# Late batches modulated on VectorE and projected beside the first scans, and the last four states summed one by one

## What was changed

- Batches 4 to 7 are modulated by VectorE (one two-scalar operation that reads PSUM) instead of ScalarE, and all batches get the convolution from TensorE's weights; the additions on VectorE go.
- The projections and SiLUs of batches 4 to 7 leave the prelude. They come in three visits at places of steps 0 and 1: TensorE projects three (the last time two) tiles, and ScalarE takes their SiLU and then loads the table for Exp and Ln again.
- The first decays come after the prelude's last VectorE modulation. Step sizes 1 to 3 are made in step 0, and 4 to 7 one in each of steps 1 to 4.
- GpSimd does five pair additions instead of six, folds the pair, and adds states 12 to 15 singly.
- The tables of places are set anew for steps 0, 1, 2 and the rest. In the tail, the gate product comes behind the last expert tile of the batch before. The loads of w1 and of the transposed x go ahead of the last load of x.
- Widths and indices go through a list of units; each unit here is one whole batch, so they are as before.

```diff
-ADDS = GROUPS - 2
+ADDS = GROUPS - 3
+SINGLES = 2 * PAIR
...
-AT = {"c": 31, "combine": 3, "o": 6, "x2": 7, "cen": 9, "sq": 8, "var": 11, "rstd": 10, "xn2": 14, "h2": 14,
-      "gate": 15, "mask": 18, "second": 20, "tile": 20, "relu": 19, "late_tile": 1, "late_relu": 1, "dt": 21,
-      "dt_abs": 19, "dt_exp": 21, "dt_relu": 22, "dt_ln": 26, "dt_sum": 30, "u": 9, "u_copy": 24, "scale": 15}
-B_GROUPS = ((1, 2, 3, 4), (5, 6, 7))
-B_AT = {0: (0, 2, 5), 1: (1, 12, 14)}
-FIRST_DT_AT = {1: 0, 2: 7, 3: 16, 4: 21, 5: 26}
-MULT_AT = {0: 22, 1: 0, 2: 0, 3: 0, 4: 11, 5: 19, 6: 11, 7: 22}
-ADD_AT = {1: 10, 2: 10, 3: 19, 4: 21, 5: 27, 6: 31}
+STEADY = {'c': 31, 'combine': 2, 'o': 6, 'x2': 7, 'cen': 9, 'sq': 8, 'var': 11, 'rstd': 10, 'xn2': 14, 'h2': 14, 'gate': 15, 'mask': 18, 'second': 20, 'tile': 20, 'relu': 19, 'late_tile': 1, 'late_relu': 1, 'u': 9, 'u_copy': 22, 'scale': 15}
+MULT_STEADY = {0: 22, 1: 0, 2: 0, 3: 0, 4: 11, 5: 19, 6: 13, 7: 22}
+ADD_STEADY = {1: 10, 2: 12, 3: 18, 4: 21, 5: 25, 6: 26, 12: 28, 13: 30, 14: 31}
+AT_0 = {'c': 27, 'u': 11, 'u_copy': 24}
+AT_1 = {'c': 31, 'combine': 4, 'o': 8, 'x2': 7, 'cen': 9, 'sq': 8, 'var': 17, 'rstd': 13, 'xn2': 12, 'h2': 14, 'gate': 19, 'mask': 17, 'second': 20, 'tile': 19, 'relu': 18, 'late_tile': 0, 'late_relu': 4, 'u': 15, 'u_copy': 21, 'scale': 11}
+AT_2 = {'c': 31, 'combine': 3, 'o': 7, 'x2': 7, 'cen': 8, 'sq': 8, 'var': 10, 'rstd': 10, 'xn2': 15, 'h2': 15, 'gate': 15, 'mask': 18, 'second': 18, 'tile': 20, 'relu': 19, 'late_tile': 1, 'late_relu': 1, 'u': 8, 'u_copy': 23, 'scale': 18}
+MULT_0 = {0: 21, 1: 0, 2: 0, 3: 2, 4: 12, 5: 19, 6: 6, 7: 25}
+MULT_1 = {0: 21, 1: 0, 2: 0, 3: 5, 4: 11, 5: 14, 6: 12, 7: 22}
+ADD_0 = {1: 10, 2: 17, 3: 18, 4: 23, 5: 23, 6: 25, 12: 27, 13: 31, 14: 31}
+ADD_1 = {1: 6, 2: 13, 3: 20, 4: 20, 5: 24, 6: 24, 12: 28, 13: 30, 14: 30}
+EARLY = [6, 6, 6, 6, 6, 6, 6]
+LEAD = [2, 2, 2, 2, 2, 2, 2, 2]
+B_AT = {0: (0, 8, 11), 1: (1, 13, 17)}
+DT_AT = {1: (0, 0, 0, 0, 3, 2, 4), 2: (0, 13, 15, 15, 17, 16, 19), 3: (0, 18, 20, 22, 23, 23, 25), 4: (1, 20, 21, 22, 22, 25, 27), 5: (2, 21, 22, 22, 23, 26, 29), 6: (3, 21, 21, 22, 23, 27, 30), 7: (4, 22, 22, 23, 23, 26, 31)}
+TAIL = {'o': 2, 'cen': 3, 'var': 4, 'gate': 6, 'sq': 2, 'rstd': 4, 'h2': 5}
+VISITS = [(0, 5, 6, ('x4', 'x5', 'z4')), (0, 16, 26, ('z5', 'x6', 'z6')), (1, 2, 3, ('x7', 'z7'))]
+B_GROUPS = ((1, 2, 3), (4, 5, 6, 7))
+AT = [AT_0, AT_1, AT_2] + [STEADY] * 5
+MULT_AT = [MULT_0, MULT_1] + [MULT_STEADY] * 6
+ADD_AT = [ADD_0, ADD_1] + [ADD_STEADY] * 6
...
             load_x(0)
             load_x(1)
+            load_x(2)
             load(ident_sb[:], ident, ld_ident)
-            load_x(2)
             load(wlow_sb[:], wlow, ld_wlow)
             load_x(3)
+            load(w1_sb[:], w1, ld_w1)
+            load(x_res[:], xT, ld_xT)
             load_x(4)
-            load(x_res[:], xT, ld_xT)
-            load(w1_sb[:], w1, ld_w1)
             load(w2_sb[:], w2, ld_w2)
             store_b(0, 1, 0)
...
+            def taps_of(b, out):
+                h1 = seq(h1_all, b)
+                nc.tensor.matmul(out, w_taps[:, 1], h1, start=True, stop=False)
+                nc.tensor.matmul(out[:, 1:T], w_taps[:, 0], h1[:, 0:T - 1], start=False, stop=False)
+                return nc.tensor.matmul(out[:, 0:T - 1], w_taps[:, 2], h1[:, 1:T], start=False, stop=True)
...
             transposes(1)
             project_z(0)
             project_x(1)
+            project_z(1)
             transposes(2)
-            project_z(1)
             first_b()
             transposes(3)
             project_x(2)
+            project_x(3)
             project_z(2)
+            project_z(3)
+            transposes(4)
             first_dt()
-            transposes(4)
-            project_z(3)
             transposes(5)
-            project_x(3)
-            project_z(4)
             transposes(6)
-            project_x(4)
             transposes(7)
-            project_x(5)
-            project_z(5)
-            project_x(6)
-            project_x(7)
-            project_z(6)
-            project_z(7)
-            pe.wait_ge(ld_w1, 16)
-            pe.wait_ge(ld_w2, 16)
-            pe.wait_ge(gate_set, 1)
...
+            def late_projections(v):
+                step, place, _, items = VISITS[v]
+                if v == 0:
+                    wait_late(pe, -1, 0)
+                else:
+                    wait_late(pe, *VISITS[v - 1][0:2])
+                for k, item in enumerate(items):
+                    what, b = item[0], int(item[1])
+                    if k == 2:
+                        pe.wait_ge(b_copied, 1 + sum(at[0:2] < (step, place) for at in B_AT.values()))
+                    wait_h1(pe, b)
+                    out = late_bank(k)
+                    if what == "x":
+                        taps_of(b, out).then_inc(late_mm, 1)
+                    else:
+                        nc.tensor.matmul(out, w_z, seq(h1_all, b), start=True, stop=True).then_inc(late_mm, 1)
...
-                expert_tile(f, EARLY_TILES)
-                expert_tile(f, EARLY_TILES + 1)
-                out_projection(j)
-                expert_tile(f, EARLY_TILES + 2)
-                centre2(j)
-                expert_tile(f, EARLY_TILES + 3)
-                variance2(j)
-                for t in range(EARLY_TILES + 4, TILES - 1):
-                    expert_tile(f, t)
-                gate(j)
-                expert_tile(f, TILES - 1)
+                for k in range(TILES - EARLY[f] + 1):
+                    if k == TAIL["o"]:
+                        out_projection(j)
+                    if k == TAIL["cen"]:
+                        centre2(j)
+                    if k == TAIL["var"]:
+                        variance2(j)
+                    if k == TAIL["gate"]:
+                        gate(j)
+                    if EARLY[f] + k < TILES:
+                        expert_tile(f, EARLY[f] + k)
                 for t in range(TILES):
                     expert_tile(j, t)
...
             def modulate(b):
                 act.wait_ge(xnt_mm, b + 1)
                 nc.scalar.activation(seq(h1_all, b), bank[:, b % XN_BANKS, :], ACT.Identity, bias=mod[:, 0, b:b + 1],
-                                     scale=mod[:, 1, b:b + 1]).then_inc(h1_done, 1)
...
-            def middle_tap(b):
-                act.wait_ge(xc_mm, b + 1)
-                nc.scalar.activation(seq(conv_all, b), xc_bank(b), ACT.Copy,
-                                     scale=col("conv", 1)).then_inc(conv_mid, 1)
...
+            def late_silus(v):
+                first = sum(len(VISITS[k][3]) for k in range(v))
+                for k, item in enumerate(VISITS[v][3]):
+                    what, b = item[0], int(item[1])
+                    act.wait_ge(late_mm, first + k + 1)
+                    if what == "x":
+                        nc.scalar.activation(seq(xs_all, b), late_bank(k), ACT.Silu).then_inc(xs_done, 1)
+                    else:
+                        nc.scalar.activation(seq(zs_all, b), late_bank(k), ACT.Silu).then_inc(zs_done, 1)
+                nc.scalar.preload_act_table_set("natural_log_exp_and_others")
 
             def copy_b(n, projected, rows, stores):
...
-            silu_x(0)
+            silu_xc(0)
             modulate(1)
+            silu_xc(1)
             silu_z(0)
             modulate(2)
-            silu_x(1)
+            modulate(3)
+            silu_xc(2)
+            silu_z(1)
+            silu_xc(3)
             copy_b(0, prep[0:B_ROWS], B_ROWS, 0)
-            silu_z(1)
-            silu_x(2)
-            modulate(3)
             silu_z(2)
+            silu_z(3)
             first_step_size()
-            modulate(4)
-            modulate(5)
-            silu_x(3)
-            silu_z(3)
-            middle_tap(4)
-            modulate(6)
-            middle_tap(5)
-            modulate(7)
-            silu_x(4)
-            silu_z(4)
-            silu_z(5)
-            middle_tap(6)
-            silu_x(5)
-            middle_tap(7)
-            silu_z(6)
             copy_u(0)
-            silu_z(7)
-            silu_x(6)
-            silu_x(7)
-            nc.scalar.preload_act_table_set("natural_log_exp_and_others")
             act.wait_ge(a_ready, 1)
-            decay(0)
-            decay(1)
+            act.wait_ge(h1_dve, BATCH - READY)
 
...
-            def convolve(b):
-                xc, out = xc_bank(b), seq(conv_all, b)
-                dve.wait_ge(conv_mid, b - PE_TAPS + 1)
-                nc.vector.scalar_tensor_tensor(out[:, 1:T], xc[:, 0:T - 1], col("conv", 0), out[:, 1:T],
-                                               ALU.mult, ALU.add).then_inc(conv_done, 1)
-                dve.wait_ge(conv_done, 2 * (b - PE_TAPS) + 1)
-                nc.vector.scalar_tensor_tensor(out[:, 0:T - 1], xc[:, 1:T], col("conv", 2), out[:, 0:T - 1],
-                                               ALU.mult, ALU.add).then_inc(conv_done, 1)
+            def modulate(b):
+                dve.wait_ge(mod_done, 2)
```

(110 more changed lines are left out.)

434 lines of the change are left out of this document (225 added, 209 removed).

## The program it belongs to

```
mod = silu(c) @ wmod                        # sa, ca, ga, sb, cb, gb per batch
h   = layernorm(x) * (1 + ca) + sa
xc, z = split(h @ W_in.T)
xs  = silu(conv3(xc))
dt  = softplus(xs @ W_low.T @ W_dt.T + b_dt) + 1e-5
s_t = exp(-exp(A_log) * dt_t) * s_(t-1) + B_t * dt_t * xs_t   # for 16 states
y   = (C * sum_over_states(s) + D * xs) @ W_out.T * silu(z)
x   = x + ga * y
h   = layernorm(x) * (1 + cb) + sb
x   = x + gb * (relu(h @ sw1 + sb1) @ sw2 + sb2 + expert_of(h))   # top-1 of 2 experts
```

## Baseline

| what | before |
|---|---|
| median of 3 runs | 324.6 us (323.12 to 326.79) |
| profiled execution, its own time | 322.99 us |
| its span in the profile | 321.2 us |
| PE (TensorE) busy in the span | 276.6 us, 86% |
| DVE (VectorE) busy | 251.4 us, 78% |
| POOL (GpSimd) busy | 226.9 us, 71% |
| ACT (ScalarE) busy | 215.7 us, 67% |
| first scan starts, last scan starts | 44.1 us, 276.2 us |
| mean of one scan | 1206 ns |
| mean of one pair addition on GpSimd | 2360 ns |

### One profiled run, no edit

How to read it: one execution, slowest core, us unless ns; L and a number is a source line. 1 busy time by engine, 2 the same in 40 slices (tenths; PEclk the granted TensorE clock), 3 DMA queues, 4 the chain that set the end, 5 groups by cost and what they waited for, 6 DMA issues and landing times.

```text
span 321.2 us, 2758 instructions
## 1 busy us (share of the span) xinstructions
PE 276.6 (86%) x664; PEld 116.5 (36%) x664; DVE 251.4 (78%) x339; ACT 215.7 (67%) x342; POOL 226.9 (71%) x129
## 2 busy tenths in 40 slices
PE   8999923424779999998999899899989999998995
PEld 8544301001124434443443343344334433443442
DVE  4767789959899899989989998998999899522000
ACT  1239998674399589858866875787587668435442
POOL 1334807997599989989998999899899988800000
PEclk9999995555799999999999999999999999999999
DMA  7978504934126525532642365265235000000000
GB/s 206 321 323 303 222 1 115 356 134 148 52 105 234 181 81 177 197 117 98 248 145 84 118 223 181 82 207 189 97 98 196 1 0 34 2 0 0 33 0 33
DMA packets 16048, 42.88 MB, mean 134 GB/s; under 512 B 1632, under 2 KB 6112, under 8 KB 15904
## 3 DMA queue, kind: packets, MB, share of 16 engines
q1 hardware_dynamic: 15456, 41.88, 37.9%
q10 hardware_dynamic: 576, 0.83, 1.0%
HBM read 40.34 MB, written 2.36 MB: 133 GB/s over the span
## 4 chain that ended last, share of the span: by engine, by line
PE 50%; DVE 18%; ACT 17%; issue 7%; POOL 3%; DMA 3%; SPq 0%; DVEq 0%; ACTq 0%; POOLq 0%
PE bank L443 15%; PE bank L455 14%; DVE s_ring L869 10%; DVE bu_ring L853 5%; ACT bank L580 4%; PE bank L423 3%; PE bank L410 3%; DMA s_ring<-in_x 3%; PE bank L428 3%; PE bank L415 3%; PE bank L411 2%; PE bank L399 2%; ACT h L656 2%; ACT bank L644 2%; POOL s_sum L988 2%
## 5 line engine op out<-in xcount | busy, mean ns | idle before, releaser
L869 DVE TENSOR_TENSOR_SCAN s_ring<-bank,bu_ring 128x512 f32<-128x512 f32 x128 | 148.4, 1206 | 3.4 <-ACT bank L580 3.1
L975 POOL TENSOR_TENSOR s_acc<-s_acc,s_ring 128x1024 f32<-128x1024 f32 x40 | 94.4, 2360 | 12.1 <-DVE s_ring L869 10.6
L455 PE MATMUL bank<-g_ring,w_sb 128*128 128x512 f32 x192 | 98.7, 596 | 1.5 <-ACT g_ring L664 1.5
L580 ACT ACTIVATE bank<-dt_all,a_neg 128x512 f32<-128x512 f32 x128 | 86.0, 686 | 18.0 <-DVE s_ring L869 17.9
L443 PE MATMUL bank<-h,w_sb 128*128 128x512 f32 x192 | 97.1, 592 | 0.0
L664 ACT ACTIVATE g_ring<-bank,cols_sb 128x512 f32<-128x512 f32 x96 | 65.7, 685 | 44.2 <-PE bank L443 44.1
L955 POOL TENSOR_TENSOR bu_ring<-b_rep,u_two 128x1024 f32<-128x1024 f32 x24 | 56.6, 2358 | 0.1
L455 PEld LDWEIGHTS bank<-g_ring,w_sb 128*128 128x128 f32 x192 | 35.8, 190 | 50.0 <-issue 39.7
L443 PEld LDWEIGHTS bank<-h,w_sb 128*128 128x128 f32 x192 | 36.5, 190 | 45.9 <-issue 44.2
L853 DVE TENSOR_TENSOR bu_ring<-b_rep,bank 128x1024 f32<-128x1024 f32 x40 | 47.5, 1204 | 0.0
L975 POOL TENSOR_TENSOR s_acc<-s_ring 128x1024 f32<-128x1024 f32 x8 | 18.9, 2360 | 14.1 <-DVE s_ring L869 14.1
(11 more groups left out here) (103 smaller groups left out, 271.8 us busy)
## 6 DMA issues: line engine op xcount, KB each, us to landing
b_rep<-b_dram SPq DMA_DIRECT2D x64, 512.0 KB, 4.6
x_res<-in_xT SPq DMA_DIRECT2D x1, 2048.0 KB, 10.8
outT<-out_sb SPq DMA_DIRECT2D x8, 256.0 KB, 2.0
s_ring<-in_x SPq DMA_DIRECT2D x3, 512.0 KB, 10.0
w_sb<-in_w SPq DMA_DIRECT2D x2, 768.0 KB, 11.0
s_ring<-in_x SPq DMA_DIRECT2D x2, 256.0 KB, 4.2
wmod_sb<-in_wmod ACTq DMA_DIRECT2D x1, 384.0 KB, 3.9
b_dram<-b_sb SPq DMA_DIRECT2D x8, 32.0 KB, 2.2
```

Source lines behind the costliest of these rows:

```text
L455: nc.tensor.matmul(net_out, w2_sb[:, e, m], g_ring[:, n % G_RING], start=False, stop=(t == TILES - 1)).then_inc(net_mm, 1)
L580: nc.scalar.activation(bank[:, q % A_RING, :], dt_all[:, i], ACT.Exp, scale=a_neg[:, n:n + 1]).then_inc(decay_done, 1)
L869: nc.vector.tensor_tensor_scan(s_ring[:, group % S_RING, n % PAIR], bank[:, q % A_RING, :], bu_ring[:, group % BU_RING, n % PAIR], 0.0, AL ...
L975: nc.gpsimd.tensor_tensor(s_acc[:], first, s_ring[:, (GROUPS * i + g) % S_RING], ALU.add).then_inc(added, 1)
```

## Timing with the edit

Faster: a run takes 1.1% less time than it did.

| | before | after |
|---|---|---|
| median | 325.22 us (323.12 to 326.79, 4 runs) | 320.73 us (320.22 to 321.15, 4 runs) |
| ratio to before, 95% interval | | 0.989, 0.9845 to 0.9936 |
| span of the profiled execution | 321.2 us | 318.9 us |

The kernel is 1.1% faster; by the ratio that is 3.6 us of 325.22, between 2.1 and 5.0. The profiled execution of before, at 322.99 us, was one of its fastest, so the two traces hold 2.3 us of the gain; what the other executions of before spent beyond that, no trace here shows.

The account below looks back on a forecast made before the run. The prediction took the kernel as bound by a prelude, eight steps with VectorE, GpSimd and TensorE nearly full, and a TensorE tail. Its terms, 4 + 1 - 1 + 2 + 1.5 = 7.5 us off 324.6, gave 317 us, between 310 and 324.

Parts of the forecast that it names:

- An earlier start of the multiplications: Prelude: late SiLUs and a table load leave the path, so VectorE's step 0 multiplications start near 37 us; 4 us gained.
- Step 0: First step: two step-size chains move out while 9 us of SiLUs and table loads enter ScalarE; 1 us gained.
- Step 1 and the third visit: Second step, which takes the third visit of projections and SiLUs: a loss of 1 us.
- Steady steps: Six later steps: single additions shrink VectorE's wait for GpSimd's sum at the seam by some 0.3 us each; 2 us gained.
- The tail: End on TensorE: the gate behind the last tile lets that tile fill the gap between variance and gate; 1.5 us gained.
- The strongest case against: Steps 0 and 1: the visits' SiLUs and table loads, 12.8 us, stall the scans in full; about 333 us.

## Afterwards

### Why the prediction was wrong

The direction was right and the size was not: 317 us and a gain of 7.6 us were forecast, and the kernel takes 320.73 us, 3.6 us less by the ratio. The change gained in step 0, where VectorE's waits for step sizes (4.72 us) went. It lost most of the early start that it was to give, since the first step size came 4.73 us later, and gave back about half of step 0's gain in steps 1 and 2 and 1.7 us in the later steps.

- **An earlier start of the multiplications, 4 us forecast, 0.82 measured.** This is the term that failed. The forecast saw the SiLUs and the table load leave the path, as they did, and let the first step size come "1 to 2 us later". It came 4.73 us later (37.70 against 32.97). TensorE's product for it even ended 7.72 us later (33.56 against 25.84); 3 us of that did not show, because before the logarithm had been ready at 29.96 us and had waited for VectorE's turn. Of the 7.72 us, 4.08 lie ahead of the first projection, project_x(0), and 3.64 behind its start, and that gives two causes.

  The identity's load was put behind a load of x of 512 KB; the transposes waited for it until 11.07 us instead of starting at 8.42, and TensorE, idle meanwhile, went on at its lower clock until about 15 us. With that load alone put back the kernel took 318.67 us, and in a second pair of runs on one chip, both with four more filler products at TensorE's start, the same load made 318.84 out of 320.70. In these two the first step size came at 35.78 and 36.26 us, in the four traces with the load late and the order of projections as changed at 36.83 to 38.36. The forecast did not price the order of the loads at all.

  And the projections of batch 3 and transposes(4) stood ahead of the first step-size product in TensorE's order, which the forecast knew and priced too low: with the projections behind it the step size came 3.05 us earlier and the kernel took 319.03 us, a gain that the trace shows and the interval of the ratio (0.9801 to 0.9893, against 0.9845 to 0.9936) does not.

  No run undoes both. What both would give together stays open: with the identity early and the longer filler the granted clock was 1.00 from 8.4 to 40 us, and the first scan still came at 41.30 us, because TensorE's transposes of batch 3 waited for VectorE, for its new order of statistics and normalisation and for the modulation that waits behind that filler.
- **Step 0, 1 us forecast, 2.27 measured up to the product of batch 0, and 5.26 by the forecast's own marks** (from its multiplications to the next step's, 32.24 to 26.98 us). The sum set the ScalarE work that came (9 us) against two step-size chains and did not look at what VectorE waited for. It waited 4.72 us for step sizes, because each chain passes over TensorE, four ScalarE operations and VectorE before the next may begin. After, it waits 3.19 us up to that product, 0.84 of them behind the first visit and 1.45 for GpSimd's sum of batch 0. This is read from the two traces; no run isolates it.
- **Step 1 and the third visit, 1 us of loss forecast, 2.79 by the forecast's marks.** From product to product steps 1 and 2 together took 59.32 us against 59.52, but that stretch holds one scan less than before. From the multiplications for step 1 to the product of batch 2, with as many scans in both, it is 66.82 us against 64.03, so about half of what step 0 gained was given back. Part of it is the wait of 1.45 us for GpSimd's sum. Another part are the step sizes of batches 4 and 5, which were made in step 0 and now in steps 1 and 2: VectorE waits 1.98 us for their logarithms and did not wait for a step size there before. No run isolates this either.

```profile
67.45 2.33 DVE L930 TENSOR_TENSOR bu_ring<-b_rep,bank 128x1024 f32<-128x1024 f32 x2
...
96.64 0.69 DVE L895 SCALAR_TENSOR_TENSOR dt_all<-dt_log,bank 128x512 f32<-128x512 f32 x1 [1.48 <-ACT dt_log L666]
...
127.83 0.69 DVE L895 SCALAR_TENSOR_TENSOR dt_all<-dt_log,bank 128x512 f32<-128x512 f32 x1 [0.50 <-ACT dt_log L666]
```

- **Steady steps, 2 us of gain forecast, 1.70 us of loss measured over five steps.** The forecast let the singles (the last four states, added one by one) shorten VectorE's wait for GpSimd at the seam by 0.3 us a step and gave no reason; the last addition covered one state before as well. But GpSimd works back to back through 11 us ahead of the seam, so its end is set by its work and not by its last operation. One addition of 1024 columns was replaced by two of 512, which cost 0.2 us more (11.42 us of work against 11.22); with the pair additions put back four steps (each from VectorE's product for one batch to that for the next) were 0.2 us shorter each, steps 6 and 7 among these five. The moved step sizes were counted as a gain where they left and as nothing where they went: steps 4 and 5 took 29.58 and 29.75 us against 29.02 and 29.03 before, and without the step sizes of batches 6 and 7 they took 29.19 and 29.20. Of the 1.70 us the pairs account for 0.42 and those step sizes for 1.01; 0.27 is left. That is about what steps 4 and 5 stayed above their former times without the step sizes (0.17 us each), so it is probably the singles there too; no run takes out both.
- **The tail, 1.5 us forecast, 0.71 measured.** The last expert tile of batch 6 did move ahead of the gate product. But its ReLU stands behind the modulation of h in ScalarE's order, as the chain after shows:

```profile
290.60 0.02 ACT h L735
...
291.32 0.68 ACT g_ring L743
...
292.04 1.12 PE bank L550 x2
293.16 0.86 PE bank L517 x2
```

The gate (L517) stands behind an output product (L550), and that waits for the ReLU (L743), so that the gate starts at 293.16 us; before, it was at 292.38, with the last tile still to come.
- **The strongest case against, visits that stall the scans in full,** did not come: VectorE waits 0.84 us behind the first visit and 0.27 us behind the second.

On GpSimd's price, the Trainium skill says in "GPSIMD Engine Reference", section 3.1, that an addition of two tensors takes about 2.6 cycles an element, and gives 4497 ns for 2048 elements. The rows agree in the slope: 1.27 us for 512 and 2.36 us for 1024 columns here, 2.1 ns an element, against 2.2 by that figure. They also show the fixed part, which that figure alone does not: half the width costs 54% of the time, and 0.08 us more pass between two that depend on each other.

### What to carry to other kernels

When work is taken off a path, follow the new program from its first load to the first step that needs it, on every engine and in the order of its queue: here a 64 KB load moved by one place and two projections put ahead of one product gave back 2.1 and 1.7 us when each was undone alone. The time at which an engine takes up a result need not be the time at which the result is ready, so a delay is to be counted from the earlier of the two. Where an engine runs back to back up to a wait, smaller operations at its end do not shorten that wait; here two in place of one made it 0.2 us longer. A chain that moves to a later step may have to be paid there: here two of them cost 0.94 us.

### What was not expected of the hardware

- TensorE's clock fell around a short wait, in one trace of each kernel. With the identity early and the short filler, TensorE idled 1.48 us ahead of the transposes, and the granted clock was 0.50 from 8.4 to 11 us and 0.54 from 11 to 14.5 us; with four more filler products, and so without that wait, it stayed at 1.00 from 8.4 us on. The same longer filler with the identity late, and a wait of 2.77 us, had 0.50 from 11 to 14.5 us. The Trainium skill states in "TensorE: Matmul & The Clock Gate", Part 1, that the lower clock is the default and that activity releases it; the traces agree in that (in the changed kernel 0.50 behind the idle stretch, and 1.00 again from 20 to 40 us, with TensorE busy all the while in between).
- The end did not gain by the higher clock: with it from 8.4 us on the kernel took 318.84 us, and 318.67 us without it. What the clock alone is worth stays open, because the longer filler that went with it also delayed VectorE's modulation by 0.66 us.
- A table load of ScalarE takes 1.28 us, and the next operation starts right behind it (34.74 + 1.28 = 36.02, and the SiLU at 36.04 in the run with the first step size ahead).
